# GpSimd's scatters in the second pass of the first dense layers wait for ScalarE's activations of the same block

## The edit

In the second pass, GpSimd's function `spread` gets a wait ahead of each block's two scatters: `s_act1` >= w + 1, the semaphore that ScalarE raises behind the fourth activation of block w and that TensorE waits for already. Block 48 has no scatters and gets no wait. No engine's instructions change their order.

```diff
@@ -883,6 +883,7 @@
                 def spread(w, slot, nodes):
 
                     if w < 4 * HALF_MLP:
+                        pool.wait_ge(s_act1, w + 1)
                         spread_part(pool, k, HALF_MLP + w // 4, w % 4 * 2, 2)
 
                 over_windows(pool, (spread, 0))
```

## The program it belongs to

```python
agg = jax.ops.segment_sum(h[src], dst, num_segments=N)
z = (1.0 + eps_gin) * h + agg
t = jnp.dot(z, W1) + b1                      # 256 -> 512
t = jax.nn.relu(_batchnorm(t, g1, bt1))      # statistics over all nodes
conv_out = jnp.dot(t, W2) + b2               # 512 -> 256
out = jax.nn.relu(_batchnorm(conv_out + h, g2, bt2))
```

## Where the time went without the edit

| what | us |
| --- | --- |
| median of 3 runs | 7548.41 |
| the runs | 7527.5 to 7551.43 |
| profiled execution, its own time | 7541.94 |
| its span from the first to the last instruction | 7539.9 |
| first pass of `gin_mlp` in it, from its first scatter to its last | 1412.7 to 1581.1 |
| second pass in it | 1590.0 to 1814.1 |

### Profiler output for the unedited kernel

The page is one execution under the profiler, slowest core; times in us unless marked ns, Lnnn a source line. Parts: engine busy times, 40 slices in busy tenths (PEclk is TensorE's granted clock), DMA queues, the critical chain, the costliest instruction groups (busy, mean ns, idle before and its releaser), DMA issues. The chain is left out here.

```text
span 7539.9 us, 81466 instructions
## 1 busy us (share of the span) xinstructions
PE 5296.2 (70%) x17709; PEld 3043.8 (40%) x17709; DVE 3152.0 (42%) x6909; ACT 575.8 (8%) x1543; POOL 4785.3 (63%) x4827
## 2 busy tenths in 40 slices
PE   5666776637765556545566688788878888888787
PEld 3333333435432323323444477333334444444444
DVE  2122444437655556575454588411111123333317
ACT  0000000224100000001000001300000000000004
POOL 5666555673766666667677633766666666666655
PEclk8677677878867677767787899765565588888869
DMA  4444333431688888865676776333333333333446
GB/s 136 131 132 127 119 116 118 129 106 57 198 260 259 261 262 261 256 181 166 208 221 214 220 206 187 122 87 88 88 88 87 90 111 117 118 118 119 121 101 191
DMA packets 693302, 1164.31 MB, mean 154 GB/s; under 512 B 104143, under 2 KB 490427, under 8 KB 692756
## 3 DMA queue, kind: packets, MB, share of 16 engines
q0 software_dynamic: 224288, 633.55, 28.8%
q1 hardware_dynamic: 468486, 525.34, 21.9%
q10 hardware_dynamic: 110, 0.23, 0.0%
HBM read 870.96 MB, written 287.77 MB: 154 GB/s over the span
## 5 line engine op out<-in xcount | busy, mean ns | idle before, releaser
L2214 PE MATMUL l_sums<-big 128*128 (+1 forms) x3520 | 1675.6, 569 | 428.8 <-issue 171.2
L195 DVE TENSOR_TENSOR big<-iota_row,dst_tab 128x512 f32<-128x512 f32 x660 | 458.2, 694 | 2265.7 <-PE l_sums L2214 653.5
L1280 POOL DMA_INDIRECT bin_rows<-staging,place_tab x832 | 987.6, 1187 | 338.0 <-issue 244.4
L1166 POOL DMA_INDIRECT big<-kv_rows,idx_tab x880 | 834.3, 948 | 508.7 <-issue 241.7
L578 POOL DMA_INDIRECT big<-in_x,big x832 | 823.4, 990 | 520.7 <-SPq L148 278.4
L2171 POOL DMA_INDIRECT big<-x_rows,place_tab x880 | 885.1, 1006 | 398.5 <-issue 239.3
L2171 POOL DMA_INDIRECT big<-x_rows,idx_tab x832 | 818.6, 984 | 441.9 <-issue 231.5
L1220 PE MATMUL es_q<-big 128*128 x1760 | 714.0, 537 | 478.1 <-issue 390.9
L2214 PEld LDWEIGHTS l_sums<-big 128*128 128x128 f32 x3520 | 755.9, 256 | 581.1 <-issue 552.4
L612 PE MATMUL l_sums<-big 128*128 x1760 | 718.9, 541 | 357.9 <-issue 241.7
L1504 PE MATMUL ws_sums<-big 128*128 128x264 f32 x1760 | 555.5, 480 | 321.6 <-issue 166.9
(11 more groups left out here) (298 smaller groups left out, 5186.9 us busy)
## 6 DMA issues: line engine op xcount, KB each, us to landing
v_edge<-big SPq DMA_DIRECT2D x880, 128.0 KB
big<-v_edge SPq DMA_DIRECT2D x220, 512.0 KB
bin_rows<-big SPq DMA_DIRECT2D x110, 520.0 KB
sims<-bin_rows SPq DMA_DIRECT2D x110, 520.0 KB
staging<-in_edges SPq DMA_DIRECT2D x104, 520.0 KB
gate_rows<-big SPq DMA_DIRECT2D x49, 512.0 KB
big<-gate_rows SPq DMA_DIRECT2D x49, 512.0 KB
big<-kv_rows,idx_tab POOLq DMA_INDIRECT x880
```

The source lines that it names most:

```text
L195: return dve.tensor_tensor(out, rows, columns.unsqueeze(2).to_broadcast([P, QUAD, P]), ALU.is_equal)
L1166: pool.indirect_dma_start(ring[:, u, :], None, k.kv_rows, bass.IndirectOffsetOnAxis(ap=k.idx[:, s:s + 1], axis=0)).then_inc(s_row[u], 16)
L1280: pool.indirect_dma_start(k.bin_rows, bass.IndirectOffsetOnAxis(ap=k.place[:, c:c + 1], axis=0), k.staging[:, g % 2, j, :], None).then_inc ...
L2214: pe.matmul(sums[:, bank_of(node[u] + turn, D)], onehot[:, u % HALF, :], flat[:, bass.ds(at, D)], start=False, stop=True, skip_group_check ...
```

## Measured

New time over old: 0.993, so faster.

The changed kernel takes 7497.89 us (median of seven runs, 7462.91 to 7521.0) against 7545.68 (7522.54 to 7551.59) for the kernel before on the same chip: a ratio of 0.993, 95% interval 0.9907 to 0.9953. The medians lie 48 us, 0.6%, apart; the interval of the ratio is a gain of 35 to 70 us. The profiled execution took 7501.83 us, with a span of 7499.8. Lines behind 886 have moved by one: `activate` is line 952, the product 970, `close` 899, the scatter 1281, the last copy 942.

The account below looks back on a forecast made before the run. GpSimd's unbroken scatters were taken to hold back TensorE's signals in the second pass, stalling its arithmetic. At 3.1 us a block the gain is 206 - 148.8 = 57 us: 7541.9 - 57 = 7485 us, range 7455 to 7525.

Parts of the forecast that it names:

- three reasons: Signals recover 11.8 us after the last scatter; first-pass waits stay under 0.5 us at 3.53 us a pair; weighted sums alike.
- 2.91 us a pair is bearable, 2.55 is not: Scatter spacing that keeps TensorE's signals on time, from a weighted-sums stretch where VectorE's wait stayed at 0.54 us.
- P: Time from one block to the next in the second pass, forecast 3.1 us; the gain is 206 - 48 P.
- steady: Second pass: GpSimd and ScalarE settle at an even spacing, P about 2.9 to 3.0 us.
- swinging: Second pass: GpSimd runs n blocks back to back, then stops until late signals come; P = 3.3 us.
- My term for a stop: Second pass: 3.6 us until signals come plus 1.65 us of activations, 5.25 us, in P = 2.55 + 5.25 / n.
- n: Blocks that GpSimd scatters without a break between stops in the second pass, forecast 7.
- The arithmetic and the tail: Second pass: 1.91 us of arithmetic a block, and 16 us without GpSimd behind the last activations, before and after.
- GpSimd setting the pace alone: Second-pass rival: slowed scatters keep signals on time, P 2.55 to 2.8, 72 to 84 us gained; chance 0.22.
- A backlog that clears slowly: Second-pass rival: signals take 11.8 us, not 3.6, at every stop; P 4.23, 7539 us, no change; chance 0.11.
- Short runs: Second-pass rival: slow clearing with four blocks between stops, P 5.9, pass 78 us longer, 7620 us; chance 0.07.
- A delay that isn't GpSimd's: Second-pass rival: TensorE is slow itself, scatters get chained to 22 us a block, 869 us more, 8411 us; chance 0.02.

Follow-up runs that it names:

- arith_first: The changed kernel, with every second-pass scatter pair waiting for block 48's activations, so all arithmetic runs ahead of the 96 scatters; the pass took 226.8 us.
- the four widths: The kernel before, without the wait, with a scratch fill of 128, 256, 400 or 640 columns ahead of each scatter pair; passes 221.3, 177.3, 150.9, 160.0 us.
- busy_pe: The kernel before, without the wait, with four more TensorE multiplications behind each block's product in the second pass, into PSUM nobody reads; the pass took 296.7 us.

## Looking back

### Why the prediction was right, and where it was off

- **The cause.** GpSimd's back-to-back scatters hold TensorE back: shown by `arith_first`, which takes the scatters away, and by the four widths, which space them. Of the three reasons that the prediction gave, the first pass was read too smoothly: its 47 waits are 0.48 us on average, but one of them took 10.4 us and the others 0.26 each. That a signal is late by a time was wrong as a picture; a rate, 1.40 us for each TensorE instruction, is what the runs show. The step built on it, one block in 22 us under an unbroken stream, holds.
- **The threshold.** "2.91 us a pair is bearable, 2.55 is not", from one stretch of the weighted sums, was the best step: 2.64 is not, 2.8 only in part, some 3.0 is. The stretch lies in another stage with other products, so that its value carried over was in part luck.
- **P.** Forecast 3.1 between 2.9 to 3.0 (steady) and 3.3 (swinging); measured 2.98, made of both. The steady part is 2.95. The swings repeat after 18.5 us for six blocks (1581.52 to 1600.03), 3.08 us a block. My term for a stop, 5.25 us, was mis-sized: 18.5 - 6 x 2.55 = 3.2, of which 2.75 are the stop itself (3.05 us of idling for the usual 0.30) and the rest scatters slowed on the way. It had 3.6 us from GpSimd's stop to the signals, taken from the weighted sums; here ScalarE starts at 1598.11, 1.1 us after the last scatter's end (1596.01 + 0.97). With 1.1 for 3.6 and the predicted n = 7 the swinging P is 2.94. n was 6, and that 7 came so near is in part luck: the 8.4 us in it were counted from 4050.60, where no stream begins, since another scatter ends 0.30 us before it. And 3.1 was the middle of two ways of running, of which I could not tell which it would be.
- **The arithmetic and the tail.** 1.91 us a block and 16 us measured as predicted. A wait that is met costs nothing, also as predicted: 0.30 us of idling stand ahead of such scatters.
- **The sum.** The pass gained 62.9 us against the 57 forecast. The interval of the whole, 35 to 70 us, contains both. The time, 7497.89, lies 12.9 us above 7485 all the same: the other stages' spread, by the profiles above, and not shown to be the change's. That they "should keep their lengths" can't be tested in one execution when a stage varies by 48 us of itself.
- **The rivals.** GpSimd setting the pace alone: no, it waits for ScalarE: at every stop of 3 us, and some 0.4 us beyond the usual 0.30 in the steady part. A backlog that clears slowly: no, 1.1 us at a stop, not 11.8. Short runs: no, six blocks, and the turning point that I gave, n = 6, would have meant no gain; it moved because stops cost less. A delay that isn't GpSimd's: no.
- **What slows scatters, and issuing late.** Scatters are slowed beside VectorE (1.04 to 1.22 us where 0.97 is usual), but GpSimd's busy time in the pass is 95.05 us against 93.99 before, 1.1 us more. The Trainium skill, "GPSIMD Engine Reference", Specifications, has contention with instructions of two SBUF inputs; the direction agrees, and the 12 us that I worked out for it from one row do not. The Trainium skill's rule to issue early and wait late ("DMA: Bandwidth & Descriptors", Rules for kernel authors) would have made the change a loss; here the later issue was the gain, 7497.89 against 7545.68.

### What to carry to other kernels

An engine that waits for nobody can still set the pace of the others: before believing that two streams overlap, compare the stage with the sum of the two alone (here 224.1 and 226.8 us). If TensorE's rows are short and the readers of its results idle beside a stream of indirect transfers, leave a gap in the stream, by a wait on the work beside it or by a small instruction, and look for the least one that helps. Do so only where the stream has time to spare: in the weighted sums it had none, and the gap cost what it gave.

### What was not expected of the hardware

- Under indirect transfers that GpSimd issues every 1.28 us, TensorE gets through one instruction in 1.40 us, whether it waits for semaphores or not, and weight loads count. At 1.20 us (64 rows) or half the bytes it is the same 1.40. TensorE's starts run ahead of that, by some 63 instructions as estimated from `busy_pe`.
- A little more room changes much: 0.09 us more a pair (2.64) leaves the stalls as they are, 22.4 us a block; some 0.45 us more (3.0) takes them away, beside 16 TensorE instructions in 1.87 us.
- ScalarE's signals are not held: TensorE started 0.04 us after ScalarE's activations ended. What the scatters and TensorE's completions share is open; no run here shows it, and none tells whether the recording of the traces has a part in it.
- Fills of 128 columns cost a GpSimd that scatters only 0.09 us of their 0.22, since they begin in the 0.30 us that otherwise pass between two scatters.
